# Moving one VectorE feature step and one TensorE reduction in the attention loop of a fused layer

## The chip, the cores and the metric

The kernel runs on one core of one Trainium2 chip. The metric is the device time of one execution in microseconds (us), taken as the median of several executions. One further execution was recorded by the hardware profiler; all rows below come from it.

## What is computed

Eight sequences of 512 tokens with 128 features pass through linear attention, a layer norm, a mixture of eight experts of which each token takes its best two, and a second layer norm. Cut to what matters:

```python
qkv = x @ w_qkv                                        # x: (8, 512, 128)
q_proj = elu1(einsum('bhnd,hdf->bhnf', q, proj))       # 16 heads of 8, 32 features each
k_proj = elu1(einsum('bhnd,hdf->bhnf', k, proj))
kv     = einsum('bhnf,bhnd->bhfd', k_proj, v)
k_sum  = k_proj.sum(axis=2)
attn   = einsum('bhnf,bhfd->bhnd', q_proj, kv) / (einsum('bhnf,bhf->bhn', q_proj, k_sum) + 1e-8)
x      = layernorm(x + attn @ w_out + b_out)
scores = l2norm(x @ Wp.T) @ l2norm(sim).T / temperature
top_v, top_i = top_k(scores, 2);  probs = softmax(top_v)
h      = gelu(x @ W1[e] + b1[e]);  eo = h @ W2[e] + b2[e]     # for the two chosen experts e
out    = layernorm(x + sum_k probs[k] * eo[top_i[k]])
```

## The kernel before

Each engine has its own hand-written program, and semaphores join them. The order of the calls in a program is the order in which the engine executes, so an instruction that waits holds back all that stands behind it on its engine.

The work has two stages. The **attention stage** is a loop over the sequences, `s` from 1 to 7 after a first round for `s = 0`. It is a software pipeline: round `s` computes the features of sequence `s`, finishes the attention and first layer norm of `r = s - 1`, and routes `q = s - 2` (scores, best two experts, places in the lists of the experts). GpSimd scatters the rows of `s - 3` to their experts' lists in memory meanwhile. The **expert stage** then takes 71 tiles of 128 routed rows through both expert layers. The last two sequences are finished between its first tiles.

The names that matter, by engine:

- ScalarE, `exps(s, i)`: for each of four feature blocks `i` it writes `expo` and `relu` (lines 812 and 813). Blocks 0 and 1 are keys, blocks 2 and 3 queries. Block `i` needs the buffer that the features of block `i - 2` have read.
- VectorE, `features(s, i)` (line 952): one operation on 128x1024 elements, `min(expo, 1) + relu`, into `k_feat` (blocks 0 and 1) or `q_feat` (2 and 3).
- VectorE, `normalize_heads(r)` (line 974) writes `attnT`. `top_two(q)` (lines 1000 to 1027) waits for `inv_norm` of GpSimd and ends with `member`, the table of who chose whom. `row_statistics(r)` (lines 979 to 986) ends with `ve`. `x_low(s + 1)` (line 941), `mask_sums(s)` (959), `norm_rows(r)` (990) and `place(q)` (1040 to 1051) follow.
- GpSimd, `root_norm(q)` (line 383) makes `inv_norm`, `root_ln1(r)` (line 379) makes `rs` out of `ve`; between them stand the scatters (line 398).
- TensorE, `sums(s)` (line 565): 32 products of `k_feat` with values and with ones; it waits for both key blocks of `features`. `rank(q)` (lines 648 and 650): two small bf16 products of `member`, which `place(q)` then reads. `transpose_x(s + 1)` (line 525) stands ahead of both, `values(s + 1)` (line 531) behind, as the first product of the next round. `mix_heads(r)` (line 619) makes the rows that `row_statistics(r)` reads.

In the last round, `s = 7`, there is no `transpose_x` and no `x_low`. What follows it on TensorE is the transposition of the masked sums (line 572), the first expert tile (723), `transpose_x2(6)` (629) and `gate(6)` (640), then denominators and numerators (593, 580).

Of the kernel before, what the change touches and what calls it, by code (L numbers as in the profile page):

```python
# [15 lines left out]
def build_layer(nc, x, w_qkv, proj_matrix, w_out, b_out, wp, sim, temperature, w1, b1, w2, b2, out, comb_dram):  # L16
    SEQS, N, D = x.shape
    HEADS, HD, FEAT = proj_matrix.shape
    E, _, F = w1.shape
    P = 128  # L20
    T = N // P
# [53 lines left out]
    with ExitStack() as ctx:  # L75
# [177 lines left out]
        def cols(t):  # L253
            return slice(t * P, (t + 1) * P)
# [13 lines left out]
        def wait_if(eng, semaphore, value):  # L268
            if value > 0:
                eng.wait_ge(semaphore, value)  # L270
# [244 lines left out]
        def _(pe):  # L515
# [5 lines left out]
            def transpose_x(s):  # L521
                pe.wait_ge(s_x_in[s % 2], 16 * (s // 2) + 16)
                wait_if(pe, s_scores, s - 2)
                for t in range(T):
                    mm = nc.tensor.transpose(B[4][:, cols(t)], x_tok[:, s % 2, t, :], ident[:, :])
                mm.then_inc(s_xT, 1)

            def values(s):
                pe.wait_ge(s_xT_sb, s + 1)
                for t in range(T):  # L530
                    mm = nc.tensor.matmul(B[4][:, cols(t)], xT[:, s % 2, cols(t)], wqkv_raw[:, 2 * D:3 * D],  # L531
                                          start=True, stop=True)
                mm.then_inc(s_v, 1)

            def keys(s, i, j):
                if i == 0 and j == 0:
                    pe.wait_ge(s_xT_lo, s + 1)
                if j == 0:

                    wait_if(pe, s_relu, 4 * (s - 1) + 3 + i)  # L540
                t = cols(2 * i + j)
                mm = three(pair[1 - i][:, j, :], xT_hi[:, s % 2, t], xT_lo[:, s % 2, t], wk_hi[:, :], wk_lo[:, :])
                if j == 1:
                    mm.then_inc(s_pre, 1)

            def queries(s, i, j):
                if j == 0:
                    pe.wait_ge(s_relu, 4 * s + i + 1)
                c = cols(2 * i + j)
                mm = three(pair[1 - i][:, j, :], wq_hi[:, c], wq_lo[:, c], xT_hi[:, s % 2, :], xT_lo[:, s % 2, :])  # L550
                if j == 1:
                    mm.then_inc(s_pre, 1)

            def sums(s):
                pe.wait_ge(s_feat, 4 * s + 2)
                pe.wait_ge(s_v_tok, s + 1)
                wait_if(pe, s_scores, s - 1)
                if s == 0:
                    pe.wait_ge(s_ones, 4)
                for w in range(2):  # L560
                    for t in range(T):
                        for c in range(FC):
                            at = t * D + c * G
                            rows = v_tok[:, at:at + G] if w == 0 else ones_g[:, :]
                            mm = nc.tensor.matmul(B[5][c * G:(c + 1) * G, w * P:(w + 1) * P], rows, k_feat[:, t, cols(c)],  # L565
                                                  start=(t == 0), stop=(t == T - 1))
                mm.then_inc(s_kv, 1)

            def transpose_sums(s):
                pe.wait_ge(s_kv_m, s + 1)  # L570
                for w in range(2):
                    mm = nc.tensor.transpose(B[5][:, cols(w)], kv_m[:, w, :], ident[:, :])
                mm.then_inc(s_kv_T, 1)

            def numerators(s):
                pe.wait_ge(s_feat, 4 * s + 4)
                pe.wait_ge(s_kv_w, s + 1)
                wait_if(pe, s_x2, s)
                for c in range(FC):
                    mm = nc.tensor.matmul(B[6][c * G:(c + 1) * G, :], kv_w[:, c * G:(c + 1) * G], q_feat[:, c, :],  # L580
                                          start=True, stop=True)
                mm.then_inc(s_num, 1)

            def denominators(s):
                pe.wait_ge(s_feat, 4 * s + 4)
                pe.wait_ge(s_kv_w, s + 1)
                if s == 0:
                    pe.wait_ge(s_gw, 2)
                if s >= 2:
                    pe.wait_ge(s_pos, 4 * (s - 2) + 2)  # L590
                for c in range(FC):
                    for t in range(T):
                        mm = nc.tensor.matmul(B[7][t * G:(t + 1) * G, 0:P], ks_w[:, c * G:(c + 1) * G], q_feat[:, c, cols(t)],  # L593
                                              start=(c == 0), stop=(c == FC - 1))
                mm.then_inc(s_den, 1)
# [26 lines left out]
            def transpose_x2(s):  # L622
                pe.wait_ge(s_x2, s + 1)
                if s < SEQS - 1:
                    pe.wait_ge(s_v_tok, min(s + 3, SEQS))
                else:
                    pe.wait_ge(s_scores, SEQS - 1)
                for t in range(T):
                    mm = nc.tensor.transpose(x2T_bank(s)[:, cols(t)], x2[:, s * T + t, 0:D], ident[:, :])
                mm.then_inc(s_x2T, 1)  # L630

            def gate(s):
                pe.wait_ge(s_x2T_sb, s + 1)
                if s < SEQS - 1:
                    pe.wait_ge(s_kv_w, s + 2)
                else:
                    pe.wait_ge(s_pos, 4 * (s - 1) + 2)
                for t in range(T):
                    at = t % 2 * GW
                    mm = nc.tensor.matmul(gate_banks(s)[t // 2][:, at:at + GW], x2T[:, cols(t)], gate_w[:, :],  # L640
                                          start=True, stop=True)
                mm.then_inc(s_gate, 1)
# [50 lines left out]
            for s in range(1, SEQS):  # L693
                r, q = s - 1, s - 2
                values(s)
                for j in range(2):
                    keys(s, 0, j)
                transpose_sums(r)
                if q >= 0:
                    transpose_x2(q)  # L700
                for j in range(2):
                    keys(s, 1, j)
                if q >= 0:
                    gate(q)
                denominators(r)
                numerators(r)
                for j in range(2):
                    queries(s, 0, j)
                expand(r)
                mix_x(r)  # L710
                for j in range(2):
                    queries(s, 1, j)
                mix_heads(r)
                if s + 1 < SEQS:
                    transpose_x(s + 1)
                if q >= 0:
                    rank(q)
                sums(s)

            def transpose_tile(i):  # L720
                pe.wait_ge(s_xt[i % XR], 16 * (i // XR) + 16)
# [215 lines left out]
        def _(dve):  # L937
# [6 lines left out]
            def features(s, i):  # L944
                dve.wait_ge(s_relu, 4 * s + i + 1)
                if i < 2:
                    wait_if(dve, s_kv, s)
                    dst = k_feat[:, 2 * i:2 * i + 2, :]
                else:
                    wait_if(dve, s_num, s)  # L950
                    dst = q_feat[:, 2 * i - 4:2 * i - 2, :]
                nc.vector.scalar_tensor_tensor(  # L952
                    out=dst.rearrange("p j n -> p (j n)"), in0=expo[:, i % 2, :], scalar=1.0, in1=relu[:, i % 2, :],
                    op0=ALU.min, op1=ALU.add).then_inc(s_feat, 1)
# [15 lines left out]
            def normalize_heads(s):  # L970
                dve.wait_ge(s_num_sb, s + 1)
                dve.wait_ge(s_spread, s + 1)
                wait_if(dve, s_mix, s)
                nc.vector.tensor_tensor(attnT[:, :], num[:, :], B[7], ALU.mult).then_inc(s_attnT, 1)
# [233 lines left out]
            for s in range(1, SEQS):  # L1208
                r, q = s - 1, s - 2
                invert(r)  # L1210
                if q >= 0:
                    guard_norms(q)
                features(s, 0)
                normalize_heads(r)
                if q >= 0:
                    top_two(q)
                features(s, 1)
                row_statistics(r)
                if s + 1 < SEQS:
                    x_low(s + 1)  # L1220
                features(s, 2)
                mask_sums(s)
                norm_rows(r)
                if q >= 0:
                    place(q)
                features(s, 3)
                if q >= 0:
                    weigh(q)
                if q == EARLY - 1:
                    first_list()  # L1230
# [145 lines left out]
            s = SEQS - 1  # L1376
# [44 lines left out]
```

## Time and profile before

| what | us |
|---|---|
| median of 3 runs | 303.51 |
| lowest and highest | 302.3, 303.71 |
| the profiled execution | 303.1 |
| its span, first to last instruction | 301.2 |
| TensorE busy | 281.7 (94%) |
| VectorE busy | 203.9 (68%) |
| ScalarE busy | 192.2 (64%) |
| GpSimd busy | 178.6 (59%) |

The profiled execution lasted 303.1 us, of which 301.2 us are its span and 1.9 us lie around it. The attention loop fills the span from about 20 to 131 us, the mixed stretch in which the last two sequences are finished runs to about 180 us, and from there to 282 us the expert tiles follow each other on TensorE. A timeline row gives start, length, engine, line, operation, tile and count; a bracket at its end gives how long the engine stood idle before it and who released it. Times in a timeline are microseconds from the start of the span.

### The profile page before, as it was taken

The numbers are of one execution on the slowest core, as the hardware profiler recorded it, in microseconds if no ns is written. First come the engines' busy times: TensorE is split into PE (matmuls) and PEld (weight loads), VectorE is DVE, ScalarE is ACT, GpSimd is POOL, SyncE is SP. The second block draws the span as 40 slices with busy tenths as digits, with TensorE's granted clock in tenths as the row PEclk, the third lists the DMA queues.
The fourth block names the chain that finished last, engine by engine and source line by source line (L and its number), as shares of the span: only waits on it lengthen the run. The fifth ranks groups of instructions, "written<-read, shape, count | busy, mean of one in ns | idle before, by whom it ended". The sixth has DMA issues, their size and how long they took to land.

```text
span 301.2 us, 9189 instructions
## 1 busy us (share of the span) xinstructions
PE 281.7 (94%) x2738; PEld 253.1 (84%) x2738; DVE 203.9 (68%) x786; ACT 192.2 (64%) x518; POOL 178.6 (59%) x204
## 2 busy tenths in 40 slices
PE   5999999999999999959999899999999999999970
PEld 3787878787878878748899889999999999999960
DVE  1586749596768988685766675544444688988851
ACT  4588496867776767836367446666556665778742
POOL 2500121677786776786766777777765547666741
PEclk9999999999999999997999999999999999999996
DMA  5990001011111010334311232444424534451341
GB/s 145 347 298 29 36 3 37 27 64 48 55 46 36 29 39 30 81 86 106 93 37 37 64 103 85 114 109 109 115 66 124 163 113 141 143 177 57 121 138 58
DMA packets 23556, 27.93 MB, mean 93 GB/s; under 512 B 4250, under 2 KB 16584, under 8 KB 23510
## 3 DMA queue, kind: packets, MB, share of 16 engines
q1 hardware_dynamic: 19190, 18.82, 21.7%
q0 software_dynamic: 4320, 8.53, 8.5%
q8 instruction: 24, 0.39, 0.5%
q14 instruction: 22, 0.18, 0.2%
HBM read 16.17 MB, written 11.62 MB: 92 GB/s over the span
## 4 chain that ended last, share of the span: by engine, by line
PE 63%; DVE 15%; POOL 8%; issue 7%; DMA 3%; DVEq 1%; ACT 1%; SPq 1%; ACTq 0%; POOLq 0%
PE pair L731 19%; PE pair L748 10%; PE bank L748 9%; POOL routed_rows L398 5%; DVE k_feat L952 3%; PE pair L517 3%; PE bank L565 3%; PE pair L518 2%; PE pair L519 2%; PE pair L723 2%; PE bank L593 2%; PE bank L640 2%; PE bank L531 2%; PE bank L580 1%; DVE q_feat L952 1%
## 5 line engine op out<-in xcount | busy, mean ns | idle before, releaser
L896 ACT ACTIVATE h<-pair,w_t 128x128 f32<-128x128 f32 x284 | 81.2, 369 | 53.3 <-PE pair L731 53.1
L421 POOL DMA_INDIRECT expert_rows<-y_sb,xt x71 | 72.0, 1015 | 35.9 <-DVE y_sb L1258 20.4
L398 POOL DMA_INDIRECT routed_rows<-x,slot_of x64 | 68.9, 1077 | 27.1 <-issue 21.1
L731 PE MATMUL pair<-xtT,w_t 128*128 128x128 f32 x568 | 76.0, 277 | 1.3 <-DVE w_t L1249 1.1
L731 PEld LDWEIGHTS pair<-xtT,w_t 128*128 128x128 f32 x568 | 69.0, 192 | 2.7 <-DVE w_t L1249 2.4
L1249 DVE COPY w_t<-w_sb 128x516 f32 x71 | 31.2, 440 | 23.4 <-issue 22.1
L748 PE MATMUL pair<-w_sb,h 128*128 x288 | 38.2, 276 | 0.4 <-ACT h L896 0.4
L748 PE MATMUL bank<-w_sb,h 128*128 x280 | 37.5, 277 | 0.0
L812 ACT ACTIVATE expo<-pair 128x1024 f32<-128x1024 f32 x32 | 33.0, 1031 | 4.8 <-DVE k_feat L952 2.4
L748 PEld LDWEIGHTS pair<-w_sb,h 128*128 128x128 f32 x288 | 35.0, 192 | 0.6 <-issue 0.6
L748 PEld LDWEIGHTS bank<-w_sb,h 128*128 128x128 f32 x280 | 34.0, 192 | 0.2
L813 ACT ACTIVATE relu<-pair 128x1024 f32<-128x1024 f32 x32 | 33.3, 1040 | 0.0
L379 POOL TENSOR_TENSOR rs<-ve,minus_half 128x4 f32<-128x4 f32 x8 | 11.2, 1400 | 32.2 <-DVE ve L986 32.2
L952 DVE SCALAR_TENSOR_TENSOR k_feat<-expo,relu 128x1024 f32<-128x1024 f32 x16 | 19.5, 1219 | 2.1 <-ACT relu L813 2.1
L1237 DVE COPY xtT<-pair 128x128 f32<-128x128 f32 x71 | 19.9, 281 | 0.8 <-PE pair L723 0.6
L723 PE MATMUL pair<-ident,xt 128*128 128x128 f32 x71 | 19.5, 274 | 0.6 <-DVE xtT L1237 0.6
L952 DVE SCALAR_TENSOR_TENSOR q_feat<-expo,relu 128x1024 f32<-128x1024 f32 x16 | 19.6, 1223 | 0.0
L1258 DVE TENSOR_TENSOR y_sb<-bank,w_sb 128x128 f32<-128x128 f32 x35 | 10.1, 288 | 10.9 <-PE bank L748 10.8
L1258 DVE TENSOR_TENSOR y_sb<-pair,w_sb 128x128 f32<-128x128 f32 x36 | 10.4, 288 | 10.3 <-PE pair L748 10.2
L905 ACT ACTIVATE z<-z,nm,rs 128x128 f32<-128x128 f32 x30 | 12.9, 497 | 6.3 <-DVE nm L1295 4.2
L383 POOL TENSOR_TENSOR inv_norm<-norm_c,minus_half 128x4 f32<-128x4 f32 x8 | 9.9, 1234 | 8.2 <-DVE norm_c L995 8.2
L517 PE MATMUL pair<-xT_hi,wq_hi 128*128 128x512 f32 x32 | 14.0, 437 | 0.1
(219 smaller groups left out, 507.8 us busy)
## 6 DMA issues: line engine op xcount, KB each, us to landing
xt<-routed_rows SPq DMA_DIRECT2D x71, 66.0 KB, 1.9
yb<-expert_rows SPq DMA_DIRECT2D x7, 512.0 KB, 3.4
x_tok<-in_L_attn_x_dram SPq DMA_DIRECT2D x8, 256.0 KB, 2.9
w_sb<-in_L_ffn_W_dram SPq DMA_DIRECT2D x1, 2048.0 KB, 9.5
out_dram<-z SPq DMA_DIRECT2D x7, 256.0 KB, 2.1
expert_rows<-y_sb,xt POOLq DMA_INDIRECT x71, 2.3
routed_rows<-x,slot_of POOLq DMA_INDIRECT x64, 2.4
routed_rows<-pad_rows SPq DMA_DIRECT2D x8, 66.0 KB
```

Source lines behind the costliest of these rows:

```text
L398: pool.indirect_dma_start(out=xs_dram, out_offset=bass.IndirectOffsetOnAxis(ap=slot_of[:, s, t, k:k + 1], axis=0), in_=x2[:, s * T + t, :] ...
L421: pool.indirect_dma_start(out=y_dram, out_offset=bass.IndirectOffsetOnAxis(ap=xt_u[:, i % XR, D:D + 1], axis=0), in_=y_sb[:, i % YR, :], i ...
L517: nc.tensor.matmul(dst, w_hi, m_hi, start=start, stop=False)
L723: nc.tensor.transpose(B[2][:, 0:P], xt[:, i % XR, 0:D], ident[:, :]).then_inc(s_tT, 1)
L731: mm = nc.tensor.matmul(B[i % 2][:, cols(c)], w1_t[:, i % WR, cols(c)], xtT[:, i % 2, :], start=True, stop=True)
L748: mm = nc.tensor.matmul(B[3 + i % 2][:, 0:D], h[:, i % 2, cols(c)], rows[:, bass.ds(offset, D)], start=(c == 0), stop=(c == CH - 1))
L812: nc.scalar.activation(expo[:, i % 2, :], src, ACT.Exp)
L813: nc.scalar.activation(relu[:, i % 2, :], src, ACT.Relu).then_inc(s_relu, 1)
L896: ins = nc.scalar.activation(h[:, i % 2, cols(c)], B[i % 2][:, cols(c)], ACT.Gelu, bias=w1_t[:, i % WR, F + c:F + c + 1])
L952: nc.vector.scalar_tensor_tensor(out=dst.rearrange("p j n -> p (j n)"), in0=expo[:, i % 2, :], scalar=1.0, in1=relu[:, i % 2, :], op0=ALU. ...
L1249: nc.vector.tensor_copy(w1_t[:, i % WR, :], w1_flat[:, bass.ds(shift[i], CW)]).then_inc(s_w1_t, 1)
L1258: nc.vector.tensor_tensor(y_sb[:, i % YR, :], B[3 + i % 2][:, 0:D], flat[:, bass.ds(shift[i], D)], ALU.add)\
```

## The change

Two calls change places, in the loop over `s = 1` to `7` only:

```diff
@@ tensor
                 mix_heads(r)
                 if s + 1 < SEQS:
                     transpose_x(s + 1)
+                sums(s)
                 if q >= 0:
                     rank(q)
-                sums(s)
@@ vector
                 features(s, 0)
                 normalize_heads(r)
+                features(s, 1)
                 if q >= 0:
                     top_two(q)
-                features(s, 1)
                 row_statistics(r)
                 if s + 1 < SEQS:
                     x_low(s + 1)
```

On VectorE the second key block is computed ahead of the best two; on TensorE the sums that read it stand ahead of the ranks. No instruction is added or taken away, and the programs of ScalarE, GpSimd and the DMA queue are the same. Since `q` is not negative only from `s = 2` on, six rounds (2 to 7) change. The padding rows in a block and the blend of the last rows by TensorE, which the change's title also names, are in both kernels.

VectorE, round `s = 2`, from the first key block to `x_low`. `k_feat` are the key features, `scores` to the last `member` is `top_two`, `st`, `mv` and `ve` are `row_statistics`. Before:

```order
L952 SCALAR_TENSOR_TENSOR k_feat<-expo,relu 128x1024
L974 TENSOR_TENSOR attnT<-num,bank 128x512
L1000 TENSOR_TENSOR scores<-bank,inv_norm 128x16 x2
L1007 MAX best<-scores 128x8 x4
L1010 TENSOR_TENSOR gap<-best 128x4
L1012 MAX_INDEX best_i<-best,scores 128x8 x4
L1015 TENSOR_TENSOR chosen<-iota,best_i 128x64
L1021 TENSOR_TENSOR member<-chosen 128x32
L1024 TENSOR_TENSOR member<-member 128x32
L1027 TENSOR_TENSOR member<-member 128x16
L952 SCALAR_TENSOR_TENSOR k_feat<-expo,relu 128x1024
L979 BN_STATS st<-bank 128x6 x4
```

The same place with the change:

```order
L952 SCALAR_TENSOR_TENSOR k_feat<-expo,relu 128x1024
L974 TENSOR_TENSOR attnT<-num,bank 128x512
L952 SCALAR_TENSOR_TENSOR k_feat<-expo,relu 128x1024
L1000 TENSOR_TENSOR scores<-bank,inv_norm 128x16 x2
L1007 MAX best<-scores 128x8 x4
L1010 TENSOR_TENSOR gap<-best 128x4
L1012 MAX_INDEX best_i<-best,scores 128x8 x4
L1015 TENSOR_TENSOR chosen<-iota,best_i 128x64
L1021 TENSOR_TENSOR member<-chosen 128x32
L1024 TENSOR_TENSOR member<-member 128x32
L1027 TENSOR_TENSOR member<-member 128x16
L979 BN_STATS st<-bank 128x6 x4
```

The second `k_feat` row has moved up past the eight rows of `top_two`; it now stands between `attnT` and the rows that need `inv_norm`.

TensorE, the end of round `s = 2` and the start of round 3, as one piece of the difference. L525 is `transpose_x`, L648 and L650 are `rank`, L565 is `sums`, L531 is `values` of the next round:

```order
 L619 MATMUL bank<-wo_c,attnT 128x128 x4
 L525 MATMUL bank<-ident,x_tok 128x128 x4
+L565 MATMUL bank<-k_feat,v_tok 32x128 x16
+L565 MATMUL bank<-k_feat,ones_g 32x128 x16
 L648 MATMUL bank<-member,tri 128x40
 L650 MATMUL bank<-member,ones_b 128x40
-L565 MATMUL bank<-k_feat,v_tok 32x128 x16
-L565 MATMUL bank<-k_feat,ones_g 32x128 x16
 L531 MATMUL bank<-wqkv_raw,xT 128x128 x4
 L517 MATMUL pair<-wk_hi,xT_hi 128x512
```

The 32 products of `sums` now come directly behind the transpositions, and the two of `rank` directly ahead of the next round.

## Rows read from the trace of the kernel before

**Rows 1.** The page: busy us, share of the span and instructions of each engine.
```profile
PE 281.7 (94%) x2738; PEld 253.1 (84%) x2738; DVE 203.9 (68%) x786; ACT 192.2 (64%) x518; POOL 178.6 (59%) x204
```

**Rows 2.** PE timeline: first product of rounds 2, 4, 5, 7 (start, us, engine, line).
```profile
34.31 1.16 PE L531 MATMUL bank<-wqkv_raw,xT 128*128 128x128 f32 x8
...
66.70 1.16 PE L531 MATMUL bank<-wqkv_raw,xT 128*128 128x128 f32 x8
...
83.09 1.16 PE L531 MATMUL bank<-wqkv_raw,xT 128*128 128x128 f32 x8
...
115.09 1.16 PE L531 MATMUL bank<-wqkv_raw,xT 128*128 128x128 f32 x8
```

**Rows 3.** PE timeline: ends of rounds 1, 4 and 5.
```profile
31.89 0.60 PE L525 MATMUL bank<-ident,x_tok 128*128 128x128 f32 x4
32.42 1.08 PE L565 MATMUL bank<-k_feat,v_tok 128*32 128x128 f32 x32
...
80.10 0.60 PE L525 MATMUL bank<-ident,x_tok 128*128 128x128 f32 x4
80.53 0.18 PE L648 MATMUL bank<-member,tri 128*128 128x40 bf16 x1
80.56 0.18 PE L650 MATMUL bank<-member,ones_b 128*128 128x40 bf16 x1
81.20 1.08 PE L565 MATMUL bank<-k_feat,v_tok 128*32 128x128 f32 x32 [0.46 <-DVE k_feat L952]
...
96.94 0.18 PE L648 MATMUL bank<-member,tri 128*128 128x40 bf16 x1
97.21 1.06 PE L565 MATMUL bank<-k_feat,v_tok 128*32 128x128 f32 x29
```

**Rows 4.** DVE timeline, round 4.
```profile
76.68 0.69 DVE L974 TENSOR_TENSOR attnT<-num,bank 128x512 f32<-128x512 f32 x1 [0.93 <-issue]
77.69 0.26 DVE L1000 TENSOR_TENSOR scores<-bank,inv_norm 128x16 f32<-128x16 f32 x2 [0.32 <-POOL inv_norm L383]
...
79.93 1.22 DVE L952 SCALAR_TENSOR_TENSOR k_feat<-expo,relu 128x1024 f32<-128x1024 f32 x1
81.07 0.88 DVE L979 BATCH_NORM_STATS2 st<-bank 128x6 f32<-128x128 f32 x4
...
82.40 0.17 DVE L986 TENSOR_SCALAR ve<-mv 128x4 f32<-128x4 f32 x1
```

**Rows 5.** ACT timeline, round 4: `relu` of the second key block.
```profile
75.58 1.03 ACT L813 ACTIVATE relu<-pair 128x1024 f32<-128x1024 f32 x1
```

**Rows 6.** POOL timeline, rounds 4, 6 and 7.
```profile
76.59 1.06 POOL L383 TENSOR_TENSOR inv_norm<-norm_c,minus_half 128x4 f32<-128x4 f32 x1
...
107.96 1.49 POOL L383 TENSOR_TENSOR inv_norm<-norm_c,minus_half 128x4 f32<-128x4 f32 x1
...
131.06 1.95 POOL L379 TENSOR_TENSOR rs<-ve,minus_half 128x4 f32<-128x4 f32 x1 [0.67 <-DVE ve L986]
```

**Rows 7.** DVE timeline, round 6: first key block.
```profile
107.33 1.22 DVE L952 SCALAR_TENSOR_TENSOR k_feat<-expo,relu 128x1024 f32<-128x1024 f32 x1
```

**Rows 8.** PE timeline: a gate in round 5, then the stretch behind round 7.
```profile
87.55 1.09 PE L640 MATMUL bank<-gate_w,x2T 128*128 128x136 f32 x8
...
129.61 1.08 PE L565 MATMUL bank<-k_feat,v_tok 128*32 128x128 f32 x32 [0.90 <-DVE k_feat L952]
...
132.50 0.44 PE L572 MATMUL bank<-ident,kv_m 128*128 128x128 f32 x2 [0.94 <-DVE kv_m L959]
...
133.79 0.66 PE L629 MATMUL bank<-ident,x 128*128 128x128 f32 x4 [0.75 <-DVE x L990]
135.14 2.06 PE L640 MATMUL bank<-gate_w,x2T 128*128 128x136 f32 x8 [0.69 <-ACT x2T L836]
137.13 1.83 PE L593 MATMUL bank<-q_feat,ks_w 128*32 128x128 f32 x32
```

**Rows 9.** Table by stretch: window, its length, PE busy, PEclk (granted clock), DMA.
```profile
136.00:137.00 1.00, 1.00 (x6) 0.50 0.49 139
```

## The prediction, made before the changed kernel was run

> **What bounds the kernel now.** I read the page first: TensorE is busy 94% of the span, no other engine over 68% [rows 1]. So only time that TensorE stands idle in the attention loop can be won, and only if what it waits for comes sooner. The PE timeline by rounds comes next. Take the start of `values`, the first product of a round, as the mark [rows 2]. Rounds 2 and 3 together last 66.70 - 34.31 = 32.39 us, round 4 16.39, rounds 5 and 6 together 115.09 - 83.09 = 32.00, that is 16.00 each. Inside a round the work is the same, so the differences are waits, and the place to look is the end of the round, where the change is.
>
> There, in round 4, the ranks start at 80.53 but the sums only at 81.20, after an idle time of 0.46 us that ended with `k_feat` [rows 3]. In round 5 the same step is 96.94 to 97.21, 0.27 us. Why `k_feat` is late stands in the DVE timeline [rows 4]: `attnT` ends at about 77.3, VectorE waits 0.32 us for `inv_norm` of GpSimd, does the best two in 79.93 - 77.69 = 2.24 us, and only then starts `k_feat` at 79.93. ScalarE had that block ready at 75.58 + 1.03 = 76.6 [rows 5]. So the loop in round 4 runs GpSimd, best two, `k_feat`, sums; in rounds 5 and 6 it is nearly TensorE alone.
>
> **TensorE's part in rounds 2 to 6.** With `k_feat` ahead of the best two it starts when `attnT` leaves the engine, 76.68 + 0.61 = 77.29 (0.69 less an overlap of 0.08, which `k_feat` shows with the statistics behind it: 79.93 + 1.22 against 81.07), and is done by 78.5. The sums can start at 80.1 + 0.53: in round 1, which has no ranks, sums follow `transpose_x` after 32.42 - 31.89 = 0.53 us with nothing to wait for [rows 3]. That is exactly the new order. So the sums start at 80.63 instead of 81.20 in round 4.
>
> The ranks then cost what they hid before. From `sums` to `values` the step is 83.09 - 81.20 = 1.89 us [rows 2, 3]. Two products of 0.03 us (80.53 to 80.56) make at least 0.06. Beside it, a group whose waits are met starts 0.53 us behind the transpositions in round 1, against 80.53 - 80.10 = 0.43 for the ranks in round 4, so a group's waits can show as 0.1 us. The ranks' waits will show like that behind the short products of the sums. Upper end: 0.27, the whole step from ranks to sums in round 5, which also has a wait in it. I take 0.06 + 0.09 = 0.15, since the round 1 row is the nearest to the new order.
>
> What a round then lasts: 81.20 - 66.70 = 14.50 from the mark of round 4 to its sums, less 0.57, plus 1.89, plus 0.15 = 15.97 us. That gives 32.39 - 31.94 = 0.45 for rounds 2 and 3, 16.39 - 15.97 = 0.42 for round 4 and 32.00 - 31.94 = 0.06 for rounds 5 and 6: **0.93 us** in all. With ranks at 0.06 it would be 1.38, with 0.27 it would be 0.33.
>
> Who else is moved past? The ranks need `member`. The best two now run from 78.43 to 80.67, the sums end at 82.5, so `member` is ready 1.8 us early. `place` reads the ranks after `norm_rows`, later still. The statistics of rows follow the best two at 80.67 instead of 81.07: 0.40 us sooner, of which 0.32 is the wait for `inv_norm`, now covered by `k_feat`, since `inv_norm` is there at 76.59 + 1.06 = 77.65 [rows 6]. So `ve`, `x_low` and the next `rs` are 0.4 us sooner in the rounds with that wait and keep pace with TensorE. GpSimd and what hangs on it need 77.65 - 66.18 = 11.5 us from one `ve` to the next `inv_norm` (`ve` of round 4 ends at 82.57, that of round 3 one round of 16.39 before); from `inv_norm` to `ve` it was 4.9 and is 3.8 without `k_feat`. That loop, 15.3 us, is now below 15.97, and TensorE sets the pace. ScalarE runs the `tanh` of the gap behind the best two, 0.8 us later than before, while it stands idle.
>
> **The end of the loop, round 7.** Here the sums start at 129.61, after 0.90 us of idle time, and would start about 1.0 us sooner with the ranks' own time [rows 8]. But TensorE doesn't keep this 1.0 us, as nothing of a next round stands behind. It waits for the masked sums (idle 0.94), for `x` of VectorE (0.75) and for the copy of its transposition (0.69) before the gate at 135.14. These hang on VectorE and GpSimd: `ve`, `rs` from 131.06 to 133.01, then `x` [rows 6, 8]. `ve` comes 0.40 us sooner, as in round 4, `rs` was waiting for it (0.67 idle), and so the gate starts **0.40 us** sooner beside the shift of the rounds before. From there to the end the tiles follow in a fixed order, and the shift passes through.
>
> Sum: 0.93 + 0.40 = 1.33 us. The profiled run of 303.1 would be 301.8 (span 299.9); the median of 303.51 would be **302.2**.
>
> **A rule on the shared port.** In round 6 `inv_norm` took 1.49 us and not 1.06, while `k_feat` ran from 107.33 to 108.55; it ended at 109.45, 0.9 us after `k_feat` [rows 6, 7]. The page "SBUF — State Buffer" of the Trainium skill, section "Who interferes with whom", says that a VectorE instruction with two inputs in SBUF and a GpSimd instruction that reads SBUF contend, and that whichever comes first holds the other up for its length. By this row the trace agrees. While `inv_norm` keeps its lead on the moved `k_feat` the rule leaves the sum at 1.33; without the lead it gives the second rival's time.
>
> **Rivals.** *The clock falls otherwise.* From 136 to 137 us the granted clock is 0.50, the lower of TensorE's two levels, 1.2 GHz [rows 9]; the gate takes 2.06 us against 1.09, and the denominators 1.83 [rows 8]. Ahead of it TensorE had stood idle 0.90 + 0.94 + 0.75 + 0.69 = 3.28 us in 6.5. After the change there is no wait ahead of the sums and one of 1.5 ahead of the masked sums, 2.9 us in all. If the clock stays up, the gate saves 0.97 and the denominators, in the same ratio, 0.86: 302.2 - 1.8 = 300.4. If it falls for one microsecond longer, that costs 0.5: 302.7. What the engine did before the clock fell is alike in both, which is why I leave the clock as it is.
>
> *GpSimd is blocked by the moved `k_feat`* (slower). In rounds 3, 4 and 7 `inv_norm` starts 0.7 us ahead of the new place of `k_feat` (76.59 against 77.29). If GpSimd is more than 0.7 us later, `k_feat` goes first and `inv_norm` ends 0.9 us after it, at 78.5 + 0.9 = 79.4. The best two then end at 81.65, the statistics 0.6 us later than before, and the loop through GpSimd grows again. At 0.6 us in each of the three late rounds, with the gain gone: 303.5 + 1.8 = 305.3. Against it: the `ve` on which GpSimd hangs is 0.4 us sooner, as TensorE is, so the 0.7 stays.
>
> *Nothing much is won.* Ranks cost 0.27 us each and the clock stays down longer: 0.33 + 0.40 - 0.5 = 0.2, so 303.3.
>
> *Ranks are free.* At 0.06 the sum is 1.38 + 0.40 = 1.8 us: 301.7.
>
> **How the numbers follow.** Forecast 302.2 with a chance of 0.48; ranks nearly free, 301.7, 0.17; clock stays up, 300.4, 0.12; nothing much, 303.3, 0.17; blocked GpSimd, 305.3, 0.06. About 0.5% is what a measurement of this kernel can tell from no change; from 303.51 that bound is 302.0. The first run of before, 302.3, is 1.2 us below the median, so the forecast itself falls below the bound in about a quarter of its cases: 0.12. Faster: 0.12 + 0.17 + 0.12 = 0.41. Slower: 0.06. Same: 0.53. The range from 300.8 to 303.5 leaves out the blocked GpSimd and most of the case with the clock up.
>
> **What would show it.** Rounds from mark to mark of 15.9 to 16.1 us, all alike; sums 0.53 us behind `transpose_x` with no idle time released by `k_feat`; ranks and their wait in a step of 1.95 to 2.16 from sums to `values`; no wait for `inv_norm` ahead of the scores; the gate behind round 7 some 1.3 us sooner, with about 1.5 us idle ahead of the masked sums. It would be wrong if `inv_norm` shows lengths of 1.5 us or more and the scores wait for it, if the ranks wait for `member`, or if the stretch at 1.2 GHz differs by over a microsecond.

## The result, and the profile after

| | kernel before | changed kernel |
|---|---|---|
| median of 22 runs, us | 302.9 | 301.92 |
| lowest and highest | 301.23, 304.4 | 298.81, 303.33 |
| ratio with its 95% interval | 1 | 0.9948 (0.9923 to 0.9972) |
| profiled execution, its span | 303.1, 301.2 | 299.64, 297.8 |

The change makes the kernel faster by 1.0 us at the median, where 1.3 us had been forecast. The ratio with its interval follows the mean more than the median: the means lie 1.5 us apart, 0.5%, since some executions of the changed kernel are much faster than its median. The two profiled executions lie 3.4 us apart. Why is the main question below.

The page of the changed kernel, its engines (the span is 297.8 us):

```profile
PE 279.2 (94%) x2738; PEld 250.6 (84%) x2738; DVE 204.1 (69%) x786; ACT 191.6 (64%) x518; POOL 177.7 (60%) x204
```

Its TensorE timeline, with the marks of rounds 2, 3 and 7 and the end of round 4 between them (start, us, engine, line):

```profile
34.15 1.16 PE L531 MATMUL bank<-wqkv_raw,xT 128*128 128x128 f32 x8
...
50.03 1.14 PE L531 MATMUL bank<-wqkv_raw,xT 128*128 128x128 f32 x8
...
79.29 0.60 PE L525 MATMUL bank<-ident,x_tok 128*128 128x128 f32 x4
79.82 1.08 PE L565 MATMUL bank<-k_feat,v_tok 128*32 128x128 f32 x32
80.71 1.06 PE L565 MATMUL bank<-k_feat,ones_g 128*32 128x128 f32 x32
81.70 0.19 PE L648 MATMUL bank<-member,tri 128*128 128x40 bf16 x1
81.77 1.14 PE L531 MATMUL bank<-wqkv_raw,xT 128*128 128x128 f32 x8
...
113.50 1.14 PE L531 MATMUL bank<-wqkv_raw,xT 128*128 128x128 f32 x8
```

Against [rows 2, 3]: a round is now 50.03 - 34.15 = 15.88 us, and the five rounds take 113.50 - 34.15 = 79.35 instead of 80.78. The sums follow `transpose_x` after 0.53 us with no idle time. From sums to the next mark it is 81.77 - 79.82 = 1.95 us, against 83.09 - 81.20 = 1.89 before, so the ranks in the open cost 0.06: they start where `values` started, and push it back by their own two issues.

VectorE in round 4, and GpSimd beside it:

```profile
75.87 0.69 DVE L974 TENSOR_TENSOR attnT<-num,bank 128x512 f32<-128x512 f32 x1 [0.93 <-issue]
76.47 1.22 DVE L952 SCALAR_TENSOR_TENSOR k_feat<-expo,relu 128x1024 f32<-128x1024 f32 x1
77.61 0.24 DVE L1000 TENSOR_TENSOR scores<-bank,inv_norm 128x16 f32<-128x16 f32 x2
...
79.83 0.88 DVE L979 BATCH_NORM_STATS2 st<-bank 128x6 f32<-128x128 f32 x4
```

```profile
73.86 1.92 POOL L398 DMA_INDIRECT routed_rows<-x,slot_of  x1 [0.30 <-issue]
75.79 1.05 POOL L383 TENSOR_TENSOR inv_norm<-norm_c,minus_half 128x4 f32<-128x4 f32 x1
```

The 0.32 us ahead of the scores in [rows 4] are gone, since `inv_norm` is there at 76.84 and the scores start at 77.61. `inv_norm` starts 0.68 us ahead of the moved `k_feat`: the lead of 0.7 on which the slower rival hung has held.

Behind round 7, against [rows 8]:

```profile
130.45 0.44 PE L572 MATMUL bank<-ident,kv_m 128*128 128x128 f32 x2 [1.37 <-DVE kv_m L959]
...
131.75 0.66 PE L629 MATMUL bank<-ident,x 128*128 128x128 f32 x4 [0.75 <-DVE x L990]
133.09 1.19 PE L640 MATMUL bank<-gate_w,x2T 128*128 128x136 f32 x8 [0.69 <-ACT x2T L836]
134.22 1.08 PE L593 MATMUL bank<-q_feat,ks_w 128*32 128x128 f32 x32
...
136.09 0.33 PE L723 MATMUL pair<-ident,xt 128*128 128x128 f32 x1
```

The three waits are there, the first longer than before, yet the gate takes 1.19 us and not 2.06. The tables by stretch (window, length, PE busy, granted clock, DMA) say why. Before:

```profile
135.00:136.00 1.00, 0.86 (x4) 0.65 0.37 63
...
137.00:138.00 1.00, 1.00 (x20) 0.50 0.47 132
138.00:139.00 1.00, 1.00 (x24) 0.64 0.18 38
```

With the change, at the gate and behind it:

```profile
133.00:134.00 1.00, 0.91 (x7) 1.00 0.43 127
134.00:135.00 1.00, 1.00 (x31) 1.00 0.44 124
```

In this execution the clock did not fall behind round 7. The spans come apart like this (the last column is a later execution of the same changed kernel, "fourth" below):

| stretch, us | before | change | change, fourth |
|---|---|---|---|
| start to the mark of round 2 | 34.31 | 34.15 | 34.96 |
| rounds 2 to 6 | 80.78 | 79.35 | 79.35 |
| mark of round 7 to the gate | 20.05 | 19.59 | 19.78 |
| gate to the second tile's transposition (L723) | 4.60 | 3.00 | 5.68 |
| from there to the end | 161.46 | 161.71 | 160.73 |
| span | 301.2 | 297.8 | 300.5 |

The order of the work gave 1.43 us in the rounds and 0.46 behind them. The clock gave 1.60 us from gate to second tile. The two other stretches, +0.16 and -0.25, bring the sum to the 3.4 us between the spans. The first stretch is no part of the change: it ranges from 33.9 to 34.96 us over four traces of the changed kernel.

The times of the changed kernel also fall into two groups, called heaps below. Of its 36 executions in all comparisons, 11 lie between 298.7 and 300.2 us and 25 between 301.4 and 303.4, with none between.

### The profile page after: what moved, and what is told of

The parts are those of the page before. It is cut to its first block, busy times and chain, and to the rows that moved or that the text cites. A ratio compares the mean times of both kernels' runs of the same rounds, so it can differ in the third digit from the quotient of the medians.

```text
span 297.8 us, 9189 instructions
## 1 busy us (share of the span) xinstructions
PE 279.2 (94%) x2738; PEld 250.6 (84%) x2738; DVE 204.1 (69%) x786; ACT 191.6 (64%) x518; POOL 177.7 (60%) x204
## 4 chain that ended last, share of the span: by engine, by line
PE 78%; DVE 7%; issue 4%; POOL 4%; DMA 3%; DVEq 1%; ACT 1%; SPq 1%; ACTq 0%; POOLq 0%
PE pair L731 19%; PE pair L748 10%; PE bank L748 9%; PE pair L517 5%; PE pair L519 4%; PE pair L518 4%; PE bank L565 4%; PE bank L593 2%; PE bank L531 2%; POOL routed_rows L398 2%; PE bank L640 2%; PE pair L723 2%; PE bank L612 2%; PE bank L580 2%; PE bank L619 2%
## 5 line engine op out<-in xcount | busy, mean ns | idle before, releaser
L1249 DVE COPY w_t<-w_sb 128x516 f32 x71 | 32.8, 462 | 23.3 <-issue 22.3
L723 PE MATMUL pair<-ident,xt 128*128 128x128 f32 x71 | 19.5, 274 | 0.6 <-DVE xtT L1237 0.6
```

The lines of the kernel that those rows point to most:

```text
L723: nc.tensor.transpose(B[2][:, 0:P], xt[:, i % XR, 0:D], ident[:, :]).then_inc(s_tT, 1)
L1249: nc.vector.tensor_copy(w1_t[:, i % WR, :], w1_flat[:, bass.ds(shift[i], CW)]).then_inc(s_w1_t, 1)
```

## The experiments

**The changed kernel again, three times**, without an edit (labels again, third, fourth).

> The changed kernel once more. In the attention loop both theories give the same: 15.87 us from the first product of one round to that of the next (five rounds, 79.35 us). They differ behind round 7. Theory A (the clock decides how much of the gain is seen): TensorE stands idle some 2.8 us there, and in some executions its clock falls to 1.2 GHz and in others not, so that the times lie in two heaps, near 299.3 and near 302.2, with a profile in which the stretch from gate to first expert tile takes 3.0 us at a granted clock of 1.00 or some 4.6 us at 0.5. Theory B (something else in the expert stage makes the two heaps): the stretch takes the same whatever the time is. Against the kernel before: 0.995.

> The changed kernel, one more execution with a trace, to find one of the upper heap (24 of 34 times lie above 301.4 us, 10 below 299.9). Theory A (clock): if the time is above 301.4, the trace has a stretch at 1.2 GHz behind round 7 which begins near the gate and costs the 2.6 us that lie between the heaps, so some 5 us at half speed; if it is below 299.9, there is none. Theory B: an execution of the upper heap has no such stretch, and the time went elsewhere, in the expert tiles.

> As for the one before, once more: under theory A the time and the stretch at 1.2 GHz behind round 7 go together, under theory B they don't.

Measured: "again" 302.25 us as the median of 12 runs (298.72 to 302.87), ratio 0.9939 (0.9905 to 0.9972), rounds of 15.87 us. "Third" took 300.18 us, just above the bound of 299.9 that its expectation set, with no slow stretch behind round 7 and the second tile at 136.07. "Fourth" took 302.46 us. Its TensorE timeline:

```profile
114.31 1.14 PE L531 MATMUL bank<-wqkv_raw,xT 128*128 128x128 f32 x8
...
131.27 0.44 PE L572 MATMUL bank<-ident,kv_m 128*128 128x128 f32 x2 [1.38 <-DVE kv_m L959]
...
132.57 0.84 PE L629 MATMUL bank<-ident,x 128*128 128x128 f32 x4 [0.75 <-DVE x L990]
134.09 2.18 PE L640 MATMUL bank<-gate_w,x2T 128*128 128x136 f32 x8 [0.69 <-ACT x2T L836]
...
139.77 0.33 PE L723 MATMUL pair<-ident,xt 128*128 128x128 f32 x1
```

and its table by stretch (window, length, PE busy, granted clock, DMA):

```profile
132.00:133.00 1.00, 0.43 (x4) 0.95 0.26 68
133.00:134.00 1.00, 0.40 (x3) 0.50 0.22 48
...
138.00:139.00 1.00, 1.00 (x12) 0.50 0.59 135
139.00:140.00 1.00, 1.00 (x6) 0.63 0.44 97
```

The waits are those of the execution without a fall, to 0.01 us. What differs is the clock: it falls at about 132.9 and is back at 139.7, some 6.8 us at 1.2 GHz; before the change it was some 3.4 us (granted 0.65, 0.50, 0.50 and 0.64 in the four microseconds from 135). From gate to second tile it costs 2.68 us against 1.60. Of the 2.87 us that "fourth" loses between its mark of round 7 and the second tile, 0.98 come back by the end, where its rest is shorter. Which wait of the tiles takes them up was not separated. Another 0.81 us of its longer span stand ahead of round 2, where the change plays no part. So the fall itself explains 1.9 of the 2.7 us between these two spans.

One trace with a fall and three without show that the clock and the heap go together there. They don't show it for each execution. The mean granted clock over an execution, known for all 36, is 0.975 to 0.985 in all 25 of the upper heap and 0.991 to 0.996 in seven of the lower, but 0.983 to 0.985 in the other four (298.81 to 299.83 us). This mean is rough, as it also counts a fall at the very end, where TensorE has no work left. Why these four were fast stays open, and so does why the clock falls in one execution and not in the next; that the change brings the gaps closer together is a guess that no run tests.

**TensorE filled in its waits** (labels fill and fill_again). `keep_warm(n, bank)` issues `n` transpositions of the unit matrix into a bank that nobody reads, and the added wait makes sure that this bank is free:

```diff
                 if at == "sums7":
+                    pe.wait_ge(s_relu, 4 * SEQS - 1)
+                    keep_warm(10, B[3])
                     transpose_sums(SEQS - 1)
                 if at == "gate6_num7":
+                    keep_warm(5, B[3])
                     transpose_x2(SEQS - 2)
+                    keep_warm(5, B[3])
                     gate(SEQS - 2)
```

> The changed kernel, with 10, 5 and 5 transpositions of the unit matrix, which nobody reads, in TensorE's three waits behind round 7 (idle 1.37, 0.75 and 0.69 us). Theory A: TensorE is busy there, the clock doesn't fall, and all executions lie in the lower heap, near 299.5, with a stretch from gate to first tile of 3.0 us; ratio to the kernel before 0.988 to 0.990. Theory B: two heaps as before, median near 302, ratio 0.995 or above, as the fill can only delay.

> The changed kernel with 10, 5 and 5 transpositions, once more beside the old order with fill: one heap between 298.5 and 301.2, ratio to the kernel before 0.987 to 0.990, and 0.6% below fill_before.

Measured: 299.73 us (6 runs, 298.58 to 301.15), ratio 0.988 (0.9853 to 0.9906), and in a second comparison 300.25 us (4 runs, 299.67 to 300.34), ratio 0.9899 (0.9883 to 0.9915). None of the ten lies in the upper heap, where 25 of 36 lie without the fill. Not all ten lie in the lower one, as had been expected: two, 300.86 and 301.15 us, lie between the heaps. The first of these is the profiled one, and it reached the mark of round 2 only at 35.09 us, 0.94 later than the changed kernel. The trace of fill_again:

```profile
128.72 1.29 PE L656 MATMUL pair<-ident 128*128 128x128 f32 x10
130.29 0.44 PE L572 MATMUL bank<-ident,kv_m 128*128 128x128 f32 x2 [0.28 <-DVE kv_m L963]
...
132.94 1.19 PE L640 MATMUL bank<-gate_w,x2T 128*128 128x136 f32 x8
...
135.93 0.33 PE L723 MATMUL pair<-ident,xt 128*128 128x128 f32 x1
```

From gate to second tile it takes 2.99 us, and the idle waits are down to 0.28 and 0.20. Twenty instructions that compute nothing make the changed kernel faster and empty its upper heap. With the trace of "fourth" this speaks for the clock as what makes that heap, with the four executions above as the open end. It is also the fastest version of the study: its interval in the second comparison lies wholly below that of the change alone.

**The old order filled** (label fill_before; the same edit in the kernel before, with 6, 5 and 5):

> The kernel before, with 6, 5 and 5 transpositions that nobody reads in TensorE's waits behind round 7. Theory A (the order is worth 1.9 us up to the gate, 1.43 in the rounds and 0.47 behind round 7, and the clock then gives or takes): with the clock kept up the old order saves the 1.6 us of its slow stretch, 3.0 us from gate to first tile, ratio to the kernel before 0.993 to 0.996, and it stays 1.9 us (0.6%) above the changed kernel with fill. Rival (the new order is worth less than the traces say): fill_before within 0.2% of fill_again.

Measured: 302.6 us (12 runs, 301.2 to 303.43), ratio 0.9974 (0.996 to 0.9989). That is 0.7 us below the kernel before, less than the 1.6 of the trace and short of the expected 0.993 to 0.996. In its own trace the clock stayed up and gate to second tile took 2.99 us, as expected. So in the old order the fall seems to cost less in the total than in that stretch. Without a fill it is the same: of 48 executions of the kernel before that were measured beside the experiments, the six with a mean clock of 0.99 or more took 303.36 us at the median, and the other 42 took 303.46.

Against the filled new order on the same chip it is 2.35 us, 0.8%, where 0.6% was expected. With a fill in both, then, the order is worth about twice the 1.0 us of the bare medians. Their traces show 1.80 us of it in the rounds (80.76 against 79.35) and up to the gate (20.04 against 19.65).

**Each move alone** (label vector_only keeps ranks ahead of sums; tensor_only keeps the best two ahead of `k_feat`):

```diff
 vector_only                              tensor_only
+                features(s, 1)           +                sums(s)
                 if q >= 0:                                if q >= 0:
                     top_two(q)                                rank(q)
-                features(s, 1)           -                sums(s)
```

> Only the move on VectorE; ranks stay ahead of the sums. Theory A: TensorE now waits for member at the ranks instead of for k_feat at the sums. In rounds 3 and 4 member ends 0.4 us sooner than k_feat did, so the rounds take about 16.05 us instead of 16.4; in rounds 2, 5 and 6 member ends when k_feat ended, and the two ranks come on top, 16.05 instead of 16.0. Five rounds 80.2 to 80.4 against 80.78, the gate behind round 7 sooner by another 0.45: 0.8 us in all, ratio 0.997. Rival (the VectorE move alone is the whole gain): rounds of 15.9, ratio 0.994.

> Only the move on TensorE; k_feat stays behind the best two. Theory A: the sums still wait for k_feat at the same time, and the ranks now stand behind them in the open, at 0.06 us each: five rounds 80.8 to 81.1, nothing gained behind round 7, ratio 1.000 to 1.001. Rival (the ranks stood in the way of the sums): rounds shorter by the 0.06 to 0.27 us between ranks and sums, ratio 0.998.

Measured, vector_only: 302.25 us (12 runs), ratio 0.9961 (0.9941 to 0.9981). Its rounds are even but long. The sums of round 4 no longer wait for `k_feat`; the marks around them:

```profile
66.86 1.16 PE L531 MATMUL bank<-wqkv_raw,xT 128*128 128x128 f32 x8
...
81.10 1.08 PE L565 MATMUL bank<-k_feat,v_tok 128*32 128x128 f32 x32
82.98 1.16 PE L531 MATMUL bank<-wqkv_raw,xT 128*128 128x128 f32 x8
```

A round is 82.98 - 66.86 = 16.12, five of them 80.70 (mark 34.54 to 115.24), 0.3 above the expectation. The ranks stand ahead of the sums here and wait for `member`. The gate comes 19.63 us behind its mark, 0.42 sooner than before. So this move alone brings the part behind round 7, and hardly any of the rounds.

Measured, tensor_only: 301.39 us (7 runs, 301.11 to 302.8), ratio 0.9942 (0.9922 to 0.9962). The expectation, 1.000 to 1.001, was wrong. Two of its waits and two scatters of GpSimd:

```profile
64.63 1.08 PE L565 MATMUL bank<-k_feat,v_tok 128*32 128x128 f32 x32 [0.51 <-DVE k_feat L952]
...
128.82 1.08 PE L565 MATMUL bank<-k_feat,v_tok 128*32 128x128 f32 x32 [0.56 <-DVE k_feat L952]
```

```profile
58.25 1.76 POOL L398 DMA_INDIRECT routed_rows<-x,slot_of  x1 [0.30 <-issue]
...
74.39 0.97 POOL L398 DMA_INDIRECT routed_rows<-x,slot_of  x1 [0.30 <-issue]
```

The sums still wait for `k_feat` in rounds 3 and 7. But in rounds 4 and 7 the last scatter ahead of `inv_norm` took 0.97 us, where it had taken 2.0 before, and the scores waited for nothing there: round 4 is 16.02, and the gate comes 19.63 behind its mark. The five rounds together are 80.63, 0.15 below before. These two parts make 0.57 us. Of the other 0.9 between the two spans (301.2 and 299.7), 0.22 stand ahead of the rounds and 0.71 among the tiles; whether they belong to the move stays open.

As a whole, tensor_only is as fast as the full change: 301.39 us against 302.25 of "again" in the same comparison, ratios 0.9942 and 0.9939. Vector_only has 0.9961, and all three intervals overlap. So the totals don't tell the three versions apart; what each move does is read from the rounds and waits alone.

The scatters show what makes a round of the old order long. The scatter takes long when it starts behind `k_feat` of the first key block. In the old order it was long in rounds 3, 4 and 7, in tensor_only in round 3, in fill_before in 3, 5 and 7, and each such round from 3 to 6 took about 16.4 us where the others took 16.0 to 16.1. Hundredths of a microsecond decide: in round 4 of the kernel before it starts 0.06 us behind `k_feat` and takes 2.0 us, in round 5 0.03 us behind and takes 0.98. So which rounds are hit differs from trace to trace. In "fourth" it was long in 3, 4, 5 and 7 (1.62, 1.91, 1.91 and 1.92 us), and rounds 2 to 6 took 15.87 each. The new order doesn't prevent the collision, it covers it.

**GpSimd made late** by one operation in rounds 2 to 7, in the changed kernel and in the one before:

```diff
                 if q >= 0:
+                    nc.gpsimd.tensor_tensor(spare[:, s, :], minus_half[:, :], minus_half[:, :], ALU.pow)
                     root_norm(q)
```

> The changed kernel with one more GpSimd operation (1.06 us, a power of a constant that nobody reads) ahead of the one that makes inv_norm, in rounds 2 to 7. Theory (the loop through GpSimd has slack under TensorE's 15.87 us, and inv_norm's lead of 0.7 us over the moved k_feat is what keeps them apart): inv_norm now comes behind the start of k_feat, ends 0.9 us after it, and the best two wait for it; rounds 3 to 6 take 16.1 to 16.5 us, five rounds 80.3 to 81.9 against 79.35. Rival (GpSimd never mattered in this order): rounds stay at 15.87.

> The kernel before with the same extra GpSimd operation. Theory (k_feat stands in the loop GpSimd, best two, k_feat, sums): each round from 3 to 6 grows by most of the 1.06 us, to 17.1 to 17.5, five rounds 84.5 to 86 against 80.78, and the whole kernel by 4 to 6 us. Rival (the waits in rounds 3 and 4 had another cause): five rounds below 82.

Measured, change: 306.66 us (4 runs), ratio 1.0128 (1.0067 to 1.019). GpSimd and VectorE in round 4, and the marks around it (lines past 90 stand two further than in the change, those of GpSimd one):

```profile
77.86 1.74 POOL L384 TENSOR_TENSOR inv_norm<-norm_c,minus_half 128x4 f32<-128x4 f32 x1
```

```profile
77.52 1.22 DVE L954 SCALAR_TENSOR_TENSOR k_feat<-expo,relu 128x1024 f32<-128x1024 f32 x1
79.63 0.26 DVE L1002 TENSOR_TENSOR scores<-bank,inv_norm 128x16 f32<-128x16 f32 x2 [0.89 <-POOL inv_norm L384]
```

```profile
66.20 1.14 PE L533 MATMUL bank<-wqkv_raw,xT 128*128 128x128 f32 x8
...
82.81 1.14 PE L533 MATMUL bank<-wqkv_raw,xT 128*128 128x128 f32 x8
```

`inv_norm` started 0.34 us behind `k_feat` and took 1.74 instead of 1.05; it ended at 79.60, 0.86 us after `k_feat`. Rounds 4 to 6 took 16.6 us (66.20 to 82.81 the first of them), just above the expected 16.1 to 16.5, rounds 2 and 3 still 15.9, five together 81.55. That is the slower rival, brought about by the added operation: it is real, and the lead of 0.7 us keeps it away.

By the rule of the Trainium skill on the shared port, in the page "SBUF — State Buffer", section "Who interferes with whom", the one that comes second waits for the first to end. This trace agrees for a VectorE operation that comes first: `inv_norm` ended 0.86 us after `k_feat`. With GpSimd first the measurement differs: in the changed kernel `k_feat` started 0.68 us into `inv_norm` and took its usual 1.22 us (76.47, above). The measurement decides: only GpSimd was held up here.

Measured, before: 306.26 us (5 runs, 306.1 to 309.79), ratio 1.0095 (1.0058 to 1.0132). TensorE at the end of round 4:

```profile
82.72 0.19 PE L650 MATMUL bank<-member,tri 128*128 128x40 bf16 x1 [0.35 <-DVE member L1029]
83.89 1.08 PE L567 MATMUL bank<-k_feat,v_tok 128*32 128x128 f32 x32 [0.95 <-DVE k_feat L954]
```

In the profiled execution, the slowest of the five, rounds 3 to 5 take 17.39 us and five rounds 85.01: the loop GpSimd, best two, `k_feat`, sums, growing by the full delay. The other four lie 2.8 to 3.7 us lower in time, so their rounds were probably not all that long, and the median, 2.7 us above the kernel before, misses the expected 4 to 6. In the totals the two orders end alike with a late GpSimd, 306.66 and 306.26 us. The new order started lower, so it lost more: about 1.8% against 0.95%. Its rounds are only 2.2 us of that; in its trace the gate also comes 2.16 us later behind the mark of round 7 (21.75 us), and gate to second tile takes 5.16 us with the clock down. The new order is robust only within its lead.

**The last round of VectorE in another order** (label last_round), and the same with 3, 5 and 5 filling transpositions (last_round_fill):

```diff
-                features(s, 2)
+                if s < SEQS - 1:
+                    features(s, 2)
                 mask_sums(s)
                 norm_rows(r)
+                if s == SEQS - 1:
+                    features(s, 2)
+                    features(s, 3)
                 if q >= 0:
                     place(q)
-                features(s, 3)
+                if s < SEQS - 1:
+                    features(s, 3)
```

TensorE waits for `s_relu` of the third block ahead of the masked sums, which the old order implied.

> The changed kernel with the last round of VectorE in another order: behind the statistics first the masked sums and the normed rows, then both query blocks, then the places. Theory (rs took 1.95 us in round 7 because GpSimd's operation came just behind q_feat, which has both inputs in SBUF, and had to let it end first): rs now takes 0.9 to 1.1 us, the wait ahead of the masked sums is 0.5 instead of 1.4 us, the gate starts 18.6 us behind the first product of round 7 instead of 19.6, and with 2.0 us of idle time instead of 2.8 the clock falls in fewer executions or not at all; median 298.3 to 299.5, ratio 0.982 to 0.987. Rival (rs is slow for another reason): rs stays at 1.95, the gate stays at 19.6, and two heaps remain.

> The same with 3, 5 and 5 transpositions that nobody reads in the three waits. If the clock is what is left: one heap, 298.0 to 299.2, at or up to 0.3% below last_round. If the clock no longer falls without fill either: the same as last_round, or up to 0.2 us more.

Measured: 300.53 us (6 runs, 300.04 to 302.7), ratio 0.9924 (0.9896 to 0.9952); with fill 300.94 (6 runs), ratio 0.9926 (0.9911 to 0.9941). From the trace without fill:

```profile
129.75 1.04 POOL L379 TENSOR_TENSOR rs<-ve,minus_half 128x4 f32<-128x4 f32 x1 [0.85 <-DVE ve L987]
```

```profile
130.22 0.41 PE L572 MATMUL bank<-ident,kv_m 128*128 128x128 f32 x2 [0.49 <-DVE kv_m L960]
...
131.57 0.66 PE L629 MATMUL bank<-ident,x 128*128 128x128 f32 x4 [0.83 <-DVE x L991]
132.92 2.18 PE L640 MATMUL bank<-gate_w,x2T 128*128 128x136 f32 x8 [0.69 <-ACT x2T L837]
```

The first steps are as expected: `rs` takes 1.04 us instead of 1.95 once `q_feat` is out of its way, and the gate comes 132.92 - 114.15 = 18.77 us behind its mark instead of 19.59. The times are not, at least 0.5% above the expectation. The clock fell in this trace too, after only 2.0 us of idle time, but that is not the main reason, since the fill brings nothing here. What is shows in the trace with fill, where the clock stayed up:

```profile
134.28 0.17 DVE L1055 CAST slot_of<-pos 128x8 uint32<-128x8 f32 x1
...
141.21 0.26 DVE L1004 TENSOR_TENSOR scores<-bank,inv_norm 128x16 f32<-128x16 f32 x2 [1.56 <-POOL inv_norm L383]
```

```profile
135.30 0.98 POOL L398 DMA_INDIRECT routed_rows<-x,slot_of  x1 [2.04 <-issue]
```

```profile
145.62 0.30 PE L723 MATMUL pair<-ident,xt 128*128 128x128 f32 x1 [1.19 <-DVE xtT L1246]
```

`place` now stands behind both query blocks, so `slot_of`, which the scatters read, comes 134.28 - 113.96 = 20.32 us behind the mark of round 7 instead of 132.41 - 113.50 = 18.91. GpSimd stands idle 2.04 us before it can scatter. VectorE then waits 1.56 us for `inv_norm` of sequence 6, which stands behind those scatters, and TensorE 1.19 us for VectorE. In the changed kernel that last wait is 0.27. From the mark of round 7 to this tile it is 31.66 us, against 144.61 - 113.50 = 31.11: the 0.9 us won at the gate are given back, and more. The late `place` holds up GpSimd, and GpSimd the tiles; that this is all of the 0.5% is not shown.

## Why the prediction was right, and where it was not

- **The bound** was TensorE with the end of the round as the place. Shown: the rounds lost their differences, and each wait that the change was to remove is gone.
- **Rounds 2 to 6, 0.93 us.** Measured 1.43. The start of the sums, 0.53 us behind `transpose_x`, was right to the hundredth. The term that was mis-sized is the ranks in the open: 0.15 was taken, 0.06 measured, the lower end of the bounds, five times over. I had added 0.09 for their waits from round 1; between sums and next mark there already was such a gap, and the two ranks went into it. A round of 15.87 in place of the forecast 15.97 is the whole difference.
- **Behind round 7, 0.40 us.** Measured 0.46 (0.39 to 0.46 in the three traces without a fall). `rs` took 1.95 us again and had waited for `ve` again, as the working had it.
- **The clock, left as it was.** This step failed. "What the engine did before the clock fell is alike in both" isn't enough. With nearly the same waits the clock did not fall there in three traces and fell for some 6.8 us in the fourth, against 3.4 before. By the prediction's own sign, a stretch at 1.2 GHz that differs by over a microsecond, it was wrong here. The order gives 1.9 us in the traces and the medians show 1.0, so 0.9 us are lost in between. The median of the changed kernel lies in the upper heap, which makes the clock the likely cause, but how much of the 0.9 is the clock is not shown. The forecast of 1.3 comes near the measured 1.0 by luck: a gain that was sized too small met a cost that wasn't seen.
- **The rule on the shared port.** It held with VectorE first and did not with GpSimd first. The sum didn't hang on that half.
- **Rivals.** "Ranks are free", 301.7 us, is the case that came true in the rounds. "The clock stays up", 300.4, is what three traces of the lower heap show (298.7 to 300.2 us, 11 of 36 executions). "GpSimd is blocked" did not happen, as the lead held at 0.68 us, and gpsimd_late_change shows its mechanism and about its price, 0.7 us a round where 0.6 was put. Both moves matter in the rounds: neither alone brings 15.87, and only the VectorE move takes the sums off `k_feat`. In the total of the unfilled kernels this doesn't show, as tensor_only took no longer than the full change.

## What to carry to other kernels

When an engine's stream has a consumer's input queued behind work that itself waits for a third engine, put the independent operation first: it feeds the bottleneck sooner and covers the wait, here for 0.06 us a round. Check then what the moved operation now stands next to; here 0.7 us decided between a cover and a collision. And look at the granted clock of several executions before a wait of TensorE is called cheap: behind three gaps of 1.4, 0.75 and 0.7 us the next stretch took up to 2.7 us longer, of which about 1 came back later. Filling them with products that nobody reads was worth as much as the reordering in the changed kernel, half of that or less in the old order, and nothing in last_round. So measure the total too, not only the stretch.

## What was not expected of the hardware

- The same kernel with nearly the same waits had no stretch at 1.2 GHz behind round 7 in three traces and one of 6.8 us in a fourth. Idle time alone doesn't tell which: "third" had 1.45 + 0.75 + 0.69 = 2.89 us of it with no fall, last_round 0.49 + 0.83 + 0.69 = 2.01 with one.
- GpSimd's indirect scatter is held up by `k_feat` (two inputs in SBUF) too, not only its arithmetic: 1.92 us when it starts behind `k_feat` (73.86), 0.97 when it starts ahead of it or 0.03 us behind, and in the first case it ends about 0.85 us after the VectorE operation. `k_feat` was hardly held up in return: 1.22 us, and 1.27 to 1.29 where the two started almost together.
